# Pads of 384 rows written once seven images are counted, and the last image's rows scattered ahead of tile 1's result

### What does this kernel compute?

```python
logits = x @ Wr + br
probs = softmax(logits, axis=-1)
topk_w, topk_i = top_k(probs, 2)
topk_w = topk_w / sum(topk_w, axis=-1, keepdims=True)
out = zeros_like(x)
for e in range(8):
    w = sum(where(topk_i == e, topk_w, 0.0), axis=-1)
    he = gelu(x @ Wfc[e] + bfc[e], approximate=True) @ Wproj[e] + bproj[e]
    out = out + w[:, None] * he
```

### What does the change do?

An expert gets at most 256 rows from one image. So the end of its range after eight images lies at most 256 rows behind that after seven, and a pad of 128 + 256 = 384 rows from the end after seven covers the rows wherever the last image's end falls. The last image's rows are then written over its front part. The pads are issued as soon as seven images are counted, in front of the loads of tiles 6 and 7; GpSimd waits for them to land before it scatters the last image's rows, and it scatters these in front of tile 1's result, no longer behind it. SyncE's own wait for the pads is gone.

```diff
             for e in experts:
-                row = eng.value_load(cnt_i[0:1, e:e + 1], min_val=e * CAP, max_val=e * CAP + TOK)
-                eng.dma_start(xrows[bass.ds(row, P), :], padb[:, :]).then_inc(S["pad_in"], 16)
+                row = eng.value_load(cnt_i[0:1, e:e + 1], min_val=e * CAP, max_val=e * CAP + TOK - HW)
+                eng.dma_start(xrows[bass.ds(row, HW + P), :].rearrange("(b p) c -> p b c", p=P),
+                              padb[:, :].unsqueeze(1).to_broadcast([P, 1 + T, ROW])).then_inc(S["pad_in"], 16)
...
+            pad(sp, range(E))
             for j in range(RING, EARLY):
                 load_tile(tile(0, j))
-            pad(sp, range(E))
 
             sp.wait_ge(S["tab_ok"], 1)
-            sp.wait_ge(S["pad_in"], 16 * E)
             sp.wait_ge(S["spare_in"], 16 * (SPARE + 1))
             for sem in SCAT_A:
                 sp.wait_ge(sem, 16 * T * TOPK * (N // 2))
...
             pool.wait_ge(S["fafter_ok"], 1)
-            for j in range(2):
-                scatter(tile(0, j))
+            scatter(tile(0, 0))
+            pool.wait_ge(S["pad_in"], 16 * E)
+            alone()
             scatter_rows(last_image)
-            for j in range(2, EARLY):
+            for j in range(1, EARLY):
                 scatter(tile(0, j))
...
+            dve.wait_ge(S["cnt_ok"], N - 1)
+            v.tensor_copy(cnt_i[:, :], cnt[0:1, (N - 1) % 2, :]).then_inc(S["cnt_i_ok"], 1)
             dve.wait_ge(S["w_b_in"], 16)
...
             place(last_image, B_RT_LAST)
-            dve.wait_ge(S["cnt_ok"], N)
-            v.tensor_copy(cnt_i[:, :], cnt[0:1, N % 2, :]).then_inc(S["cnt_i_ok"], 1)
             tile_step(None, first[3], first[2], None, known)
```

### What does the profiler show before the change?

One profiled execution on the slowest core, in us unless ns is written; L12 is line 12 of the kernel. 1 busy time (PEld: TensorE's weight loads), 2 busy tenths in 40 slices (PEclk: granted clock), 3 DMA queues, 4 the chain that ended last, 5 costly groups with the idle time before them and its releaser, 6 DMA issues.

```text
span 313.0 us, 9905 instructions
## 1 busy us (share of the span) xinstructions
PE 285.9 (91%) x2967; PEld 253.9 (81%) x2968; DVE 236.9 (76%) x790; ACT 218.8 (70%) x476; POOL 142.2 (45%) x153
## 2 busy tenths in 40 slices
PE   7988999999999999999778986999999999999950
PEld 6866879787887978788667985998999999999940
DVE  2335887888879798898978996787888888788750
ACT  2357688686768769686496994687777777868720
POOL 5000040172734536172757484333574574565461
PEclk9999999999999999999999999999999999999996
DMA  6996263518172553900241355332344454253322
GB/s 182 307 312 160 65 240 117 185 38 293 39 259 80 162 190 78 314 26 28 63 115 47 70 149 88 53 55 40 58 68 56 60 73 61 43 74 51 38 25 25
DMA packets 27051, 34.32 MB, mean 110 GB/s; under 512 B 4112, under 2 KB 24244, under 8 KB 26004
## 3 DMA queue, kind: packets, MB, share of 16 engines
q1 hardware_dynamic: 19876, 27.02, 29.0%
q0 software_dynamic: 7152, 7.02, 15.2%
HBM read 23.16 MB, written 10.87 MB: 109 GB/s over the span
## 4 chain that ended last, share of the span: by engine, by line
PE 51%; DVE 16%; DMA 11%; issue 7%; SPq 5%; ACT 3%; POOL 2%; POOLq 1%; DVEq 1%; ACTq 0%
PE ps L1456 14%; PE ps L1466 12%; PE ps L1236 6%; PE ps L1237 5%; DMA out<-o_sb,o_dst 5%; DMA raw<-w_ffn 4%; PE ps L1392 3%; DVE st L813 2%; PE ps L1322 2%; PE ps L1415 2%; PE ps L1416 1%; POOL h_sb L569 1%; SPq L353 1%; PE ps L1371 1%; DMA early<-xrows 1%
## 5 line engine op out<-in xcount | busy, mean ns | idle before, releaser
L600 POOL DMA_INDIRECT out<-o_sb,o_dst x39 | 69.5, 1781 | 60.6 <-DMA out<-o_sb,o_dst 32.3
L1456 PE MATMUL ps<-xt_sb,raw 128*128 128x128 f16 x1170 | 71.6, 219 | 3.3 <-issue 1.9
L1456 PEld LDWEIGHTS ps<-xt_sb,raw 128*128 128x128 f16 x1170 | 66.6, 98 | 4.2 <-issue 4.0
L1466 PE MATMUL ps<-w_hi,raw 128*128 x468 | 62.3, 247 | 2.2 <-DVE raw L1188 2.2
L1188 DVE SCALAR_TENSOR_TENSOR raw<-raw,g_sc 128x512 f16<-128x512 f32 x78 | 44.7, 614 | 20.6 <-ACT raw L780 20.5
L775 ACT ACTIVATE raw<-ps,inv_fc 128x512 f32<-128x512 f32 x78 | 41.1, 579 | 27.4 <-PE ps L1456 27.4
L1466 PE MATMUL ps<-w_lo,raw 128*128 x234 | 57.6, 246 | 0.0
L780 ACT ACTIVATE raw<-raw,g_sc 128x512 f16<-128x512 f32 x78 | 43.6, 613 | 0.0
L1466 PEld LDWEIGHTS ps<-w_hi,raw 128*128 128x128 f16 x468 | 38.1, 98 | 5.0 <-issue 2.6
L549 POOL DMA_INDIRECT xrows<-pay,dst x32 | 35.1, 1097 | 12.6 <-issue 12.6
L643 ACT ACTIVATE w_hi<-raw,w_sc 128x768 f32 (+3 forms) x32 | 31.9, 1008 | 5.1 <-DVE w_sc L864 5.1
(11 more groups left out here) (222 smaller groups left out, 574.5 us busy)
## 6 DMA issues: line engine op xcount, KB each, us to landing
raw<-w_ffn SPq DMA_DIRECT2D x8, 1344.0 KB, 7.0
early<-xrows SPq DMA_DIRECT2D x39, 97.0 KB, 2.0
raw<-w_ffn SPq DMA_DIRECT2D x8, 384.0 KB, 5.0
xcm<-x_cm SPq DMA_DIRECT2D x8, 192.0 KB, 4.6
xtm<-x_tm SPq DMA_DIRECT2D x8, 192.0 KB, 4.7
out<-t SPq DMA_DIRECT2D x8, 192.0 KB, 2.5
xrows<-padb SPq DMA_DIRECT2D x15, 97.0 KB, 9.3
out<-padb SPq DMA_DIRECT2D x8, 96.0 KB, 3.4
```

The source lines that it names most:

```text
L600: g.indirect_dma_start(out, bass.IndirectOffsetOnAxis(o_dst[:, t.u:t.u + 1], 0), o_sb[:, t.u, :], None, compute_op=ALU.add).then_inc(SCAT_ ...
L1456: last = mm(bank(B_FC[fc.g][h], P, b - a, P)[:, f - a, :], w[:, fc.g, at + f * P:at + (f + 1) * P], xt_sb[:, fc.g, x, :], start=i == 0, st ...
L1466: last = mm(B_PR[pr.g][:, 0:C], gs[:, pr.g, f, :], w[:, bass.ds(e_pr, 1), at + f * C:at + (f + 1) * C].rearrange("p e c -> p (e c)"), star ...
```

### How long did it take before?

| | |
|---|---|
| time, median of 3 runs | 314.95 us (314.65 to 314.98) |
| the profiled execution's own time | 314.9 us |
| its span | 313.0 us |
| PE (TensorE matmul) busy | 285.9 us, 91% |
| DVE (VectorE) busy | 236.9 us, 76% |
| ACT (ScalarE) busy | 218.8 us, 70% |
| POOL (GpSimd) busy | 142.2 us, 45% |
| granted TensorE clock, mean | 0.992 of full speed |
| DMA, mean | 110 GB/s |

### Faster or slower?

Change in run time: -0.82%.

| | before | changed |
|---|---|---|
| median | 315.47 us (20 runs, 314.3 to 318.0) | 312.81 us (20 runs, 311.37 to 317.59) |
| ratio to before | | 0.9918, interval 0.9897 to 0.9939 |
| profiled execution, its own time | 314.9 us | 313.81 us |
| its span | 313.0 us | 311.9 us |

The change gains 2.66 us in the medians. The medians are over all executions, the ratios leave out those that ran over 1.5% longer than the fastest of their kernel. The profiled execution of the changed kernel is one of its longer ones: the spans of the nineteen that the ratio counts, the profiled one among them, lie at 309.5 to 310.3 us (8 of 19), 310.7 to 310.9 us (3) and 311.7 to 312.1 us (8). What its trace shows holds for an execution of the last group.

What follows compares the result with a forecast made beforehand. It took TensorE to bound the kernel nearly everywhere, except for one 2.08 us wait for tile 8's load, which the change removes: 314.95 - 2.1 = 312.9 us, range 312.2 to 314.6 us.

Steps and rivals of the forecast that it cites:

- the pads no longer stand between the last counts and the load of tile 8: Before tile 8: pads landing at 187.39 us released its load, 1.43 us later, and TensorE idled 2.08 us.
- The pads land by about 176 us: SyncE's queue: pads start near 162, pace about 1.1 staying near 1.4 us each, last issue by 173, landing near 176.
- SyncE's pace: Pad issues on SyncE: about 1.1 us a pad, expected to stay near 1.4 us despite three times the data.
- The last image's scatters start at 176.7 us: GpSimd: with tile 1's result behind them, scatters start at 176.7 rather than 179.05 us, end about 182.1, not 184.44.
- The load of tile 6 is still early for its turn: SyncE's queue behind the early pads: the load moves back a little but still comes early for TensorE's turn.
- Tile 1's result leaves later and the ring absorbs it: Output of tile 1 and those behind it: leaves some microseconds later, absorbed by their ring of six buffers.
- The whole wait of 2.08 us goes: TensorE before tile 8: tile in by 190.0 us, before 190.37, so all 2.08 us go and reach the end.
- The strongest way to slower: Late pads hold GpSimd's last scatters until 187.3 us; tile 8 in at 199.9, 7.6 us later, 322.5 us; slower 0.06.
- The 14.3 us in its sum: Slower case: taken as the slowest pad's time and counted from 173 us, so scatters start at 187.3.
- the main sum: Last scatters end at 182.1 us, land within 3.0 at 185.1; then 1.43 and 3.50 us bring tile 8 by 190.0.
- The new order gives 2.35 us: GpSimd: last image's rows before tile 1's result, so their scatters start at 176.7 rather than 179.05 us.

Runs made afterwards that it cites:

- second set: The changed kernel run again with no edit, on a chip where the kernel before took 315.15 us: 312.17 us (12 runs), ratio 0.993 (0.9908 to 0.9952).

### Why was the prediction right in its sum, and where its steps missed?

The prediction was 312.9 us, from 314.95 us and a wait of 2.1 us that goes; measured were 312.81 us against 315.47 us before, and 312.17 us against 315.15 us in a second set. Below, full pads are those of 384 rows, cut pads have only the 128 to 384 rows that these inputs need, and the new order is the last image's rows in front of tile 1's result. The agreement to 0.1 us is in part luck: the wait was gone in one trace of two only, and the medians moved by 2.66 and 2.98 us all the same.

- **The main cause: the pads no longer stand between the last counts and the load of tile 8.** The prediction said that this load, the first of a late tile, was released by the pads at 187.39 us and cost TensorE a wait of 2.08 us. Right. With the new order alone, pads as before, the kernel took 314.72 us, ratio 1.0001 (0.9962 to 1.0041), and the pads still released the load. TensorE still waited 1.94 us for it. With the pads early and no larger than these inputs need, and the old order, it took 312.74 us, ratio 0.9934 (0.9906 to 0.9961), and the wait was gone. The early pads bring the gain without the new order, provided that their traffic is light.
- **The pads land by about 176 us.** This step failed. It kept SyncE's pace (the issues end at 171.04, even earlier than the 173 forecast) and added a landing of some 3 us; but with the three-fold data, 2.4 MB, the sixteen DMA engines are busy nearly all of the time (the pads' queue alone 92.4% of 168 to 174 us). In one trace the last pad landed at 178.83, 8.16 us behind the start of its issue, in another at 176.90, 5.94 us behind it. With pads of 54% the size a landing took 1.8 to 3.9 us.
- **The last image's scatters start at 176.7 us.** It failed with it: 179.93 us in one trace of the changed kernel, 177.99 us in another. From there the sum held. In the second trace they were issued by 183.21, tile 8 was turned at 189.37 with no wait, and the span was 310.0 us. In the first they were issued by 184.80, 1.83 us of the wait remained, and the span was 311.9 us. The later one is 1.9 us longer, with the same start of the tiles. The start of the scatters is not all of that difference: with cut pads in the old order they were issued by 184.24, 0.56 us before the 184.80 of the first trace, and nothing waited. The load of tile 8 took 2.2 us there and 3.42 us in the first trace; what makes it longer is open.
- **The load of tile 6 is still early for its turn.** It held, by a hair: it took 7.0 us instead of 2.1, landed at 179.04, and TensorE turned the tile at 179.18. With pads of 512 rows TensorE waited 0.90 us for it.
- **Tile 1's result leaves later and the ring absorbs it.** It held: the result was issued at 185.11 instead of 176.73, and from tile 8 to the end TensorE took 118.24 us instead of 118.28.
- **The whole wait of 2.08 us goes.** This is true of one trace of two. The spans of sixteen of nineteen executions of the changed kernel fall into a group at 309.5 to 310.3 us and one at 311.7 to 312.1 us, which could be executions without and with the wait. But only the two traces show it, and a span alone does not tell: the traced execution with cut pads had a span of 311.6 us without the wait, as its images took 1.4 us longer.
- **The pads are near a limit.** With pads of 512 rows the kernel took 314.26 us, ratio 0.9985 (0.9956 to 1.0014), the last rows started at 180.25 us and TensorE waited 1.97 us for tile 8. The strongest way to slower, late pads that hold the last rows, is a real mechanism; it cost most or all of the gain there, not 7.6 us. The 14.3 us in its sum were no pad of this kind: they are the landing of the first write to `out`, at 10.4 us. Its sum also slips in the landing of the last rows, 2.3 us where the main sum has 3.0. The slowest of these pads that the traces show took 8.16 us.
- **The new order gives 2.35 us.** It was put down to taking tile 1's result out of the rows' way, with no word on tile 0's. With the full pads early and the old order the kernel took 315.27 us, ratio 1.002 (0.9991 to 1.005). In its trace the last pad had landed at 176.72 us, but tile 1's result waited 5.58 us for the landing of tile 0's, began at 178.37 us, and the rows behind it at 180.23 us. With light pads and the old order tile 1's result began at 177.00 us and nothing was lost. So these runs show no gain of the order by itself. It is the cure for what the large pads do to tile 0's landing.

Where the traces differ is seen by stages of TensorE (starts of the fc products, us):

| kernel | tile 0 | tile 0 to 7 | tile 7 to 8 | tile 8 to end |
|---|---|---|---|---|
| before | 160.32 | 28.22 | 6.18 | 118.28 |
| changed, first trace | 160.01 | 27.72 | 5.93 | 118.24 |
| changed, second trace | 160.11 | 27.59 | 4.44 | 117.86 |
| cut pads | 161.45 | 27.79 | 4.44 | 117.92 |
| cut pads, old order | 160.07 | 28.28 | 4.44 | 118.01 |
| full pads, old order | 159.99 | 27.67 | 6.81 | 118.63 |
| new order alone | 159.71 | 27.77 | 6.22 | 119.00 |
| pads of 512 rows | 159.34 | 27.88 | 6.08 | 118.30 |

Between tile 7 and tile 8 the wait costs 1.5 to 2.4 us, and it is there or not. The step from tile 0 to 7 is 0.3 to 0.6 us shorter in all kernels but the one with cut pads in the old order; that is no sure part of the gain, as the new order alone has it too and gains nothing; more of it below. The images end anywhere from 159.3 to 161.5 us, whatever the change, so the spans of two single traces can't carry a difference of 1 us; the stages can. Against the trace of before the two of the changed kernel are 1.1 and 3.0 us shorter; the wait of tile 8 gives 0.25 and 1.74 us of it. So the wait is the main cause, but it does not add up to the 2.66 us of the medians, and the rest is not shown.

### What carries over to other kernels?

A write that only fills a place can be issued before the exact place is known, if it is made large enough to cover every case. It then leaves the chain of waits at the end, but the larger bytes are paid for in other landings, here scatters that took 8.1 us beside the full pads and 2.5 us beside pads of 54% the size. So size such a write by when it must have landed, and look at what waits for a landing in that stretch before the order of the issues. When two traces differ by as much as the effect, cut both into stages at the same instructions, and take another trace before believing that an effect is absent.

### What did the runs show that I had not expected?

**The clock fell behind the wait in two traces.** Behind its wait of 2.01 and 1.94 us for tile 8 TensorE's granted clock fell in the kernel with the full pads in the old order and in that with the new order alone. Their stretches of 192 to 196 us (busy us and instructions of PE, PEld, DVE, ACT, POOL; granted clock; DMA share; GB/s), the first of the former:

```profile
192.00:196.00 4.00, 4.00 (x36) 3.79 (x35) 0.90 (x4) 1.16 (x4) 0.22 (x1) 0.58 0.46 79
```

and of the latter:

```profile
192.00:196.00 4.00, 4.00 (x40) 3.72 (x38) 1.58 (x5) 0.91 (x4) 1.56 (x1) 0.60 0.57 92
```

In the changed kernel, first trace, which also waited, the same stretch had the full clock:

```profile
192.00:196.00 4.00, 3.97 (x56) 3.27 (x54) 1.91 (x6) 1.80 (x6) 2.76 (x2) 1.00 0.54 72
```

A mean of 0.58 is a part of the stretch at 1.2 GHz and the rest at 2.4. From the products of tile 8 to those of tile 9 it took 4.43 and 4.51 us there, 3.73 to 3.88 us in the others that waited. Of five traces with the wait two have the fall, of three without it none. So a wait that is removed may save some tenths of a microsecond more than its length. For executions without a trace the place of a fall is not known, but their mean clock is. Both traces with this fall have a mean of 0.977. A mean of 0.978 or less stands in 24 of 90 executions of the four kernels whose one trace has the wait (before, the old order with full pads, the new order alone, the pads of 512 rows), and in 1 of 56 of the changed kernel and of the two with cut pads. That makes the clock a likely part of what the wait does not explain; how much of the gain it is, is not shown. Not every fall hangs on the wait: in the traces of the changed kernel the clock of 154 to 160 us was 0.72, in that of the kernel before 1.00. That is a likely reason, not a shown one, why of the 1.17 us by which the changed kernel was ahead at the first load of a tile 0.31 us were left at tile 0.

**One copy on VectorE was longer in three traces.** Behind the step from tile 0 to tile 7 that is 0.3 to 0.6 us shorter stands VectorE's copy of tile 7's weights, which TensorE needs. In the kernel before:

```profile
186.99 1.59 POOL L600 DMA_INDIRECT out<-o_sb,o_dst  x1 [0.30 <-issue]
...
187.55 0.89 DVE L949 COPY raw<-w_hi 128x1536 f16 x1
```

and in the changed kernel, first trace, with GpSimd idle beside it:

```profile
187.07 0.56 DVE L950 COPY raw<-w_hi 128x1536 f16 x1
```

With cut pads in the old order it took 0.89 us again, beside an issue of GpSimd that began at 186.80, and with pads of 512 rows 0.78 us, beside one from 185.67 to 187.28 us. But an issue of GpSimd beside the copy is not enough: with full pads in the old order one ran from 186.01 to 187.65 us, and the copy at 187.00 took 0.56. So the time is lost in three traces of eight, and what loses it is open.
